# Gated cross-attention with a routed tail: tail scores in 64-row tiles, and five pieces of work placed on GpSimd

### What is the reference?

```python
# 1. cross-attention, 32 heads of 8
q = layernorm(x) @ Wq.T
kv = concat([ctx @ Wk.T, ctx @ Wv.T], -1).reshape(b, m, 32, 8, 2)
k, v = kv[..., 0], kv[..., 1]
q, k = rmsnorm(q), rmsnorm(k)                     # over the 8 of a head
x = x + tanh(g_xattn) * softmax(q @ k.T * 8**-0.5) @ v
# 2. the tail: causal attention of 56 tokens with one shared key and value head
h = layernorm(x)
gating = softmax(h @ W_gate.T)                    # 16 heads, the largest is taken
q, k, v = split(h @ W_qkv.T, 3)                   # each 16 heads of 16
k_shared = k of the chosen head                   # 56 x 16
v_shared = v of the chosen head * its gate
att = softmax(causal(q @ k_shared.T * 16**-0.5))  # 16 heads of 56 x 56
x = x + tanh(g_ffn) * att @ v_shared
```

### What does the change do?

- In the tail the key matrix `ks_bd` has 4 head blocks rather than 8. The score of one pair is cut in 64-row and 64-column tiles of TensorE: `r` picks the rows (and the accumulator bank), `j` the columns. Weights of q are laid out accordingly, and the mask has a copy in the upper 64 rows.
- Layer norm, key repeat and final addition of the tail go from VectorE to GpSimd.
- In the main loop VectorE writes each part of the keys once; GpSimd copies both parts into the other half of `kp`, and the DMA transpose waits for that (`kp_done`).
- `AHEAD_P`, `AHEAD_N`, `AHEAD_T` each grow by one, `kt` and `v9` have one more buffer.

```diff
-KT_BUFS, KP_BUFS, K_BUFS, C_BUFS, R_BUFS = 5, 3, 4, 3, 3
+KT_BUFS, KP_BUFS, K_BUFS, C_BUFS, R_BUFS = 6, 3, 4, 3, 3
-AHEAD_P, AHEAD_N, AHEAD_T = 6, 3, 8
+AHEAD_P, AHEAD_N, AHEAD_T = 7, 4, 9
-VB = 9
+VB = 10
...
-        ks_bd = sb("ks_bd", [P, 2, 8, N])
+        ks_bd = sb("ks_bd", [P, 2, 4, N])
...
         def ffn_gpsimd(pool):
+            def norm_rows(t):
+                pool.wait_ge(nw, (9 if t < PAIRS - 1 else 12) + 3 * CHUNKS)
+                if t > 0:
+                    pool.wait_ge(f_t1, t)
+                nc.gpsimd.tensor_scalar(xn2[:], xs[:, t + 1], mv[:, 1, t, 0:1], rst[:, 1, t:t + 1],
+                                        ALU.subtract, ALU.mult).then_inc(f_xn, 1)
+            def repeat_k(t):
+                pool.wait_ge(f_kv, t + 1)
+                if t > 0:
+                    pool.wait_ge(f_t2, t)
+                nc.gpsimd.tensor_copy(ks_rep[:], kvs[:, 0:1].broadcast_to((P, 8, FD))).then_inc(f_rep, 1)
...
+            def add_out(t):
+                pool.wait_ge(f_yo, t + 1)
+                nc.gpsimd.tensor_tensor(xs[:, t + 1], xs[:, t + 1], yo[:].rearrange("p h d -> p (h d)"), ALU.add
+                                        ).then_inc(f_out, 1)
+            for u in range(-4, PAIRS):
+                if is_tile(u + 4):
+                    norm_rows(u + 4)
+                if is_tile(u + 2):
+                    build_k(u + 2)
+                if is_tile(u + 3):
+                    repeat_k(u + 3)
+                if is_tile(u):
+                    add_out(u)
...
                 for c in range(2):
-                    for mask in range(2):
+                    for r in range(2):
+                        rows = slice(HALF * r, HALF * r + HALF)
                         for j in range(2):
-                            dst = S[HALF * j:HALF * j + HALF, c, 0:8 * N]
-                            if mask:
-                                tail = nc.tensor.matmul(dst, causal[:], spread[:].rearrange("p h k -> p (h k)"),
-                                                        start=False, stop=True)
-                            else:
-                                nc.tensor.matmul(dst, qt2[:, t % 2, c, HALF * j:HALF * j + HALF],
-                                                 ks_bd[:, j].rearrange("p h k -> p (h k)"), start=True, stop=False)
+                            nc.tensor.matmul(S[HALF * j:HALF * j + HALF, r, c * 4 * N:(c + 1) * 4 * N],
+                                             qt2[rows, t % 2, c, HALF * j:HALF * j + HALF],
+                                             ks_bd[rows, j].rearrange("p h k -> p (h k)"), start=(c == 0), stop=False,
+                                             skip_group_check=True)
+                for r in range(2):
+                    rows = slice(HALF * r, HALF * r + HALF)
+                    for j in range(2):
+                        tail = nc.tensor.matmul(S[HALF * j:HALF * j + HALF, r, 0:8 * N], causal[rows],
+                                                spread[rows].rearrange("p h k -> p (h k)"), start=False, stop=True,
+                                                skip_group_check=True)
...
             for T in range(NT):
-                sp.wait_ge(lo_done, T + 1)
+                sp.wait_ge(kp_done, T + 1)
...
-            for u in range(NT // 2):
-                keys_eps(u)
-                keys_rsqrt(u)
+            def keys_repeat(T):
+                pool.wait_ge(lo_done, T + 1)
+                parts = kp[:, T % KP_BUFS]
+                nc.gpsimd.tensor_copy(parts[:, :, 2:4], parts[:, :, 0:2]).then_inc(kp_done, 1)
+            for u in range(NT // 2 + 1):
+                if u < NT // 2:
+                    keys_eps(u)
+                if u > 0:
+                    keys_repeat(2 * u - 2)
+                if u < NT // 2:
+                    keys_rsqrt(u)
+                if u > 0:
+                    keys_repeat(2 * u - 1)
...
-                nc.vector.tensor_copy(kp[:, T % KP_BUFS].rearrange("p h (b a) d -> p h b a d", a=2)[:, :, :, 0], hat
-                                      ).then_inc(hi_done, 1)
+                nc.vector.tensor_copy(kp[:, T % KP_BUFS, :, 0], khat[:]).then_inc(hi_done, 1)
...
-                nc.vector.tensor_tensor(parts[:, :, :, 1], hat, parts[:, :, :, 0], ALU.subtract).then_inc(lo_done, 1)
+                nc.vector.tensor_tensor(parts[:, :, 1], khat[:], parts[:, :, 0], ALU.subtract).then_inc(lo_done, 1)
```

More of the change, by code:

```diff
@@ L63, in gated_attention_kernel @@
         ident16 = sb("ident16", [P, P], F16)
-        mask8 = sb("mask8", [P, 8])
-        causal = sb("causal", [HALF, HALF], BF16)
-        spread = sb("spread", [HALF, 8, N], BF16)
+        mask4 = sb("mask4", [P, 4])
+        causal = sb("causal", [P, HALF], BF16)
+        causal2 = sb("causal2", [P, 2, HALF], BF16)
+        spread = sb("spread", [P, 8, N], BF16)
         gates = sb("gates", [P, 2])
@@ L168, in gated_attention_kernel @@
         newton, khat_done, hi_done, lo_done = map(sem, ("newton", "khat_done", "hi_done", "lo_done"))
+        kp_done = sem("kp_done")
         kt_ready = [sem(f"kt_ready{n}") for n in range(KT_BUFS)]
@@ L183, in gated_attention_kernel @@
             "f_exp"))
-        f_t3, f_pt, f_y, f_ry, f_out, f_stored = map(sem, ("f_t3", "f_pt", "f_y", "f_ry", "f_out", "f_stored"))
+        f_t3, f_pt, f_y, f_ry, f_yo, f_out, f_stored = map(sem, (
+            "f_t3", "f_pt", "f_y", "f_ry", "f_yo", "f_out", "f_stored"))
         def q_steps(eng, step, after_first=None):
@@ L231, in ffn_gpsimd, with build_k @@
         def ffn_gpsimd(pool):
-            def build_k(T):
-                pool.wait_ge(f_kst, T + 1)
+            def norm_rows(t):
[9 more added lines that the diff above has]
+                nc.gpsimd.tensor_copy(ks_rep[:], kvs[:, 0:1].broadcast_to((P, 8, FD))).then_inc(f_rep, 1)
+            def build_k(t):
+                pool.wait_ge(f_kst, t + 1)
                 nc.gpsimd.tensor_tensor(
                     ks_bd[:], ks_t[:].rearrange("p (j o k) -> p j o k", j=2, o=1)[:, :, :, 0:N]
-                    .broadcast_to((P, 2, 8, N)),
-                    mask8[:].rearrange("p (j h o) -> p j h o", j=1, o=1).broadcast_to((P, 2, 8, N)), ALU.mult
+                    .broadcast_to((P, 2, 4, N)),
+                    mask4[:].rearrange("p (j h o) -> p j h o", j=1, o=1).broadcast_to((P, 2, 4, N)), ALU.mult
                 ).then_inc(f_ksb, 1)
-            for t in range(PAIRS):
-                build_k(t)
+            def add_out(t):
[11 more added lines that the diff above has]
+                    add_out(u)
         NORMS = ((0, 0, PAIRS // 2), (0, PAIRS // 2, PAIRS), (1, 0, PAIRS - 1), (1, PAIRS - 1, PAIRS))
@@ L343, in ffn_vector @@
         def ffn_vector(dve):
-            def row(T):
-                return xs[:, bass.ds(T + 1, 1)].rearrange("p o d -> p (o d)")
             def gate(t, T):
@@ L368, in gate @@
                 dve.wait_ge(f_gate, T * 6 + 5)
+                if t > 0:
+                    dve.wait_ge(f_rep, T)
                 nc.vector.tensor_reduce(kvs[:], kvm[:].rearrange("p e h d -> p e d h"), AX.X, ALU.add
@@ L371, in gate @@
                 dve.wait_ge(f_kv, T + 1)
-                nc.vector.tensor_copy(ks_rep[:], kvs[:, 0:1].broadcast_to((P, 8, FD))).then_inc(f_rep, 1)
                 dve.wait_ge(f_gexp, T + 1)
@@ L398, in finish @@
                 nc.vector.reciprocal(ry[:], got[:, :, FD]).then_inc(f_ry, 1)
-                dve.wait_ge(f_ry, T * 2 + 1)
+                dve.wait_ge(f_ry, T + 1)
+                if T > 0:
+                    dve.wait_ge(f_out, T)
                 nc.vector.tensor_tensor(yo[:], got[:, :, 0:FD], ry[:].rearrange("p (h o) -> p h o", o=1)
[L401 to L404, removed]
+                                        .broadcast_to((P, FH, FD)), ALU.mult).then_inc(f_yo, 1)
             def step(u, U):
@@ L408, in step @@
                     centre(u + 1, U + 1)
-                if is_tile(u + 4) and u + 4 > 0:
-                    dve.wait_ge(f_t1, U + 4)
-                    normed(xn2[:], 1, U + 4).then_inc(f_xn, 1)
                 if is_tile(u + 3):
@@ L432, in project2 @@
                 if t > 0:
-                    pe.wait_ge(f_rep, T)
+                    pe.wait_ge(f_kv, T)
                 else:
@@ L483, in weigh2 @@
                 if t > 0:
-                    pe.wait_ge(f_out, T)
+                    pe.wait_ge(f_yo, T)
                 for h in range(8):
@@ L565, in _ @@
                                     pattern=[[-1, P]], channel_multiplier=1).then_inc(s_id, 1)
-            nc.gpsimd.memset(causal[:], 0.0).then_inc(s_id, 1)
+            nc.gpsimd.memset(causal2[:], 0.0).then_inc(s_id, 1)
             pool.wait_ge(s_id, 3)
-            nc.gpsimd.affine_select(out=causal[:], in_=causal[:], compare_op=ALU.is_ge, fill=MASKED, base=0,
-                                    pattern=[[1, HALF]], channel_multiplier=-1).then_inc(s_id, 1)
+            for j in range(2):
```

(30 more changed lines are left out.)

### Where does the old version spend its time?

The page is one execution under the profiler, slowest core; times in us unless marked ns, Lnnn a source line. Parts: engine busy times, 40 slices in busy tenths (PEclk is TensorE's granted clock), DMA queues, the critical chain, the costliest instruction groups (busy, mean ns, idle before and its releaser), DMA issues.

```text
span 1414.2 us, 62978 instructions
## 1 busy us (share of the span) xinstructions
PE 1351.1 (96%) x26218; PEld 961.9 (68%) x26218; DVE 1177.0 (83%) x2828; ACT 1172.4 (83%) x2587; POOL 426.7 (30%) x1187
## 2 busy tenths in 40 slices
PE   3679999999999999999999999999999999979997
PEld 3557777777777777777777777777777777755664
DVE  7868888888888888878888888888888888857996
ACT  2759898998989898989898989898989899873454
POOL 1023333333323333333333333333333333311121
PEclk9999999999999999999999999999999999988999
DMA  5038778878777888887787967877887777840000
GB/s 127 5 73 135 133 129 133 129 132 126 135 129 131 128 134 129 130 120 134 126 133 128 133 129 132 127 136 128 132 135 128 133 129 130 127 73 4 15 18 21
DMA packets 462007, 159.45 MB, mean 113 GB/s; under 512 B 408331, under 2 KB 461723, under 8 KB 461726
## 3 DMA queue, kind: packets, MB, share of 16 engines
q1 hardware_dynamic: 461726, 155.42, 66.6%
HBM read 52.86 MB, written 1.84 MB: 39 GB/s over the span
## 4 chain that ended last, share of the span: by engine, by line
PE 91%; ACT 3%; DVE 2%; DMA 2%; issue 1%; SPq 1%; DVEq 0%; ACTq 0%
PE Y L979 37%; PE PV L1004 23%; PE XC L922 10%; PE S L989 8%; PE XK L1019 2%; PE Y L445 2%; PE S L469 2%; DMA kt<-kp 1%; PE XK L441 1%; PE PV L487 1%; PE S L476 1%; ACT prob L691 1%; DMA wn_kv<-in_L_xattn_Wv_dram 1%; PE S L948 1%; PE S L466 1%
## 5 line engine op out<-in xcount | busy, mean ns | idle before, releaser
L691 ACT ACTIVATE prob<-S 125x896 f32<-125x896 f32 x768 | 666.5, 931 | 4.2 <-PE S L989 4.1
L1004 PE MATMUL PV<-prob,v 125*27 125x168 f32 (+1 forms) x9216 | 372.7, 295 | 0.9 <-ACT prob L691 0.8
L810 DVE COPY kc<-Y 128x256 f32<-128x256 f32 x384 | 163.1, 425 | 140.0 <-ACT ksq L678 137.6
L1004 PEld LDWEIGHTS PV<-prob,v 125*27 125x27 f32 (+1 forms) x9216 | 246.9, 103 | 46.5 <-ACT prob L691 1.3
L979 PE MATMUL Y<-w_hi,cth 128*128 128x512 f32 x768 | 272.8, 436 | 5.2 <-DVE kc L810 5.0
L837 DVE TENSOR_TENSOR kp<-khat,kp 128x512 f16<-128x512 f32 x384 | 266.0, 693 | 13.3
L586 POOL TENSOR_TENSOR kme<-kms,c_eps 128x64 f32<-128x64 f32 x192 | 83.8, 437 | 565.7 <-DVE kms L814 565.7
L979 PE MATMUL Y<-w_hi,ctl 128*128 128x512 f32 x768 | 242.3, 396 | 0.0
L979 PE MATMUL Y<-w_lo,cth 128*128 128x512 f32 x768 | 241.8, 395 | 0.0
L675 ACT COPY v<-Y 128x256 f32<-128x256 f32 x384 | 143.6, 374 | 88.3 <-PE Y L979 88.1
L989 PEld LDWEIGHTS S<-q_t,kt 32*128 32x128 f16 x12288 | 105.6, 91 | 147.4 <-issue 140.9
(11 more groups left out here) (145 smaller groups left out, 1304.1 us busy)
## 6 DMA issues: line engine op xcount, KB each, us to landing
cx<-in_ctx_dram SPq DMA_DIRECT2D x384, 125.0 KB
kt<-kp SPq DMA_TRANSPOSE x384, 3.6
xs<-in_x_dram SPq DMA_DIRECT2D x4, 448.0 KB
out_dram<-xs SPq DMA_DIRECT2D x32, 56.0 KB
wn_qkv<-in_L_ffn_W_qkv_dram SPq DMA_DIRECT2D x1, 768.0 KB, 11.3
xs<-in_x_dram SPq DMA_DIRECT2D x4, 64.0 KB
wn_q<-in_L_xattn_Wq_dram SPq DMA_DIRECT2D x1, 256.0 KB, 7.2
wn_kv<-in_L_xattn_Wk_dram SPq DMA_DIRECT2D x1, 256.0 KB, 8.2
```

The costliest lines, as they stand in the source:

```text
L691: nc.scalar.activation(dst, S[0:MT, 2 * half:2 * half + 2, 0:448], ACT.Exp, scale=DH ** -0.5).then_inc(done, 1)
L810: nc.vector.tensor_copy(kc[:, T % K_BUFS], Y[:, 0:256].rearrange("p (h d) -> p h d", d=DH)).then_inc(y_free, 1)
L1004: tail = nc.tensor.matmul(PV[32 * quad:32 * quad + heads * VW, at * N:(at + heads) * N], v9[0:MT, T % VB, h * VW:(h + heads) * VW], prob[0 ...
```

### How long did it take before?

| what | before |
|---|---|
| time, median of 3 runs | 1414.92 us (1412.79 to 1415.64) |
| the profiled execution: its own time, its span | 1415.99 us, 1414.2 us |
| granted TensorE clock, mean | 0.988 of full speed |
| busy share TensorE, VectorE, ScalarE, GpSimd | 96%, 83%, 83%, 30% |
| 60 to 1280 us (main loop): TensorE, VectorE, GpSimd busy | 1196.27, 1014.38, 392.67 of 1220 us |
| 1340 to 1380 us (tail): TensorE, VectorE, ScalarE, GpSimd busy | 40.00, 38.21, 19.42, 8.45 of 40 us |
| tail, VectorE: addition L403, key repeat L372, mean of one | 425 ns, 227 ns |
| tail, GpSimd: `ks_bd` L234 of 896 columns, mean of one | 1689 ns |
| main loop, GpSimd: 64 columns L586, L593, mean of one | 437 ns, 324 ns |

### What happened to the run time?

Run time went down by 0.71%.

| what | before | after |
|---|---|---|
| time, median | 1415.28 us (4 runs) | 1406.87 us (4 runs) |
| ratio, 95% interval | | 0.9929 (0.9909 to 0.995) |
| the profiled execution: span | 1414.2 us | 1405.1 us |
| first context transpose of the loop, start | 66.20 us | 65.70 us |
| first `score`, start | 95.03 us | 97.19 us |

The kernel became 0.7% faster, but the span hides two opposite movements. Behind the last score it is 18.0 us shorter (149.5 - 131.5). Up to that point it is longer: 2.7 us from the first context transpose to the first score (31.49 against 28.83 us), and 6.7 us from the first score to the last (1176.4 against 1169.7 us). With 0.5 us won before, that is 18.0 + 0.5 - 2.7 - 6.7 = 9.1 us of span.

The account below looks back on a forecast made before the run. The prediction took TensorE to bound the tail, busy all 40 us from 1340 to 1380 us, with VectorE close behind. Its sum was 1414.9 - 15 (tail steps) - 2 (ramps) + 2 (longer start), about 1400 us, between 1392 and 1411.

Parts of the forecast that it names:

- TensorE's scores in the tail: Tail, each step: four tiles working at once cut the scores from 2.40 to about 1.2 us, so each step loses 1.2 us.
- The sum for the tail: Tail: about 13 full steps give 15 us, and the ramps on both sides perhaps 1 to 3 us.
- the ramps: Both sides of the tail's full steps: perhaps 1 to 3 us gained besides the 15 us.
- VectorE does not become the limit: Tail: VectorE, busy 38.21 of 40 us, loses norm, repeat and addition (1.24, 0.23, 0.42 us), more than TensorE loses.
- GpSimd's own work: Tail: with three more operations and its longest halved, GpSimd works an estimated 2.7 us of a 6.6 us step.
- The norm's 1.24 us: Tail, VectorE: it ends just as GpSimd's 1.69 us instruction ends, so part of it looks like waiting for GpSimd.
- GpSimd's copy of the keys as the strongest way to slower: Main loop: holding up VectorE, 0.1 us reaching TensorE in each of 384 tiles adds 38 us; slower had chance 0.09.
- One more step ahead lengthens the start by some 1 to 2 us: Start of the main loop: the greater lead costs some 1 to 2 us, entered in the sum as 2 us.
- yields nothing: Main loop: VectorE sheds about 0.4 us a tile but already idles 0.34 us, and TensorE is 98% busy; no gain.

### Why was the prediction right in its direction and range, and 7 us too low?

The change was forecast at 1400 us, between 1392 and 1411; it took 1406.87 us where the kernel before took 1415.28, a ratio of 0.9929 (0.9909 to 0.995).

**The main cause of the gain was forecast: TensorE's scores in the tail.** The argument was that TensorE fills the tail and that four 64x64 tiles side by side leave 1.2 us of the scores' 2.40 us. They took 1.11 us, and the step went from 7.76 to 6.57 us. The sum for the tail was 15 us for 13 steps and 1 to 3 us for the ramps; measured, the tail is 18.0 us shorter, and 18.1 us shorter from its first score to its last. With the score tiles alone in the kernel before, that stretch was 13.1 us shorter and the whole took 0.9887 (0.9853 to 0.9921) of the time before.

**VectorE does not become the limit: right, with a nuance.** Taking norm, repeat and addition off VectorE, alone, in the kernel before, left the step at 7.76 us and the time at 1.0013 (0.9998 to 1.0028) of before. Behind the score tiles it is what keeps VectorE from becoming the limit: with the score tiles alone the step is 6.96 us and VectorE sets it, with both it is 6.57 us and TensorE sets it. From the first tail score to the last that is 101.25 against 96.25 us, 5.0 of the 18.1 us. GpSimd's own work was put at 2.7 us of a step and is 3.16 us, which cost nothing, as it still waits for its inputs.

**The norm's 1.24 us was partly waiting for GpSimd: right.** Where GpSimd's instruction had ended before it, the same norm took 0.41 us. The Trainium skill's "GPSIMD Engine Reference", section "Specifications", says that GpSimd shares its SBUF interfaces with VectorE, with contention for VectorE instructions in a 2-port performance mode or with two SBUF inputs; the trace agrees that some VectorE instructions are held, with 1.24 against 0.41 us, but no run shows that this one is of either kind.

**GpSimd's copy of the keys as the strongest way to slower: it did not come.** The copy takes 0.61 us a tile. It does hold VectorE up a little: the product that norms the keys takes 456 to 466 ns in the four kernels with the copy and 423 to 432 ns in the four without it, some 0.03 us a tile. But VectorE still idled 0.67 us before its key copy, and ordinary steps of the loop kept 2.98 us. With the copy in place and the lead put back, the steps at which a new batch entry begins took 4.88 and 2.98 us, as in the kernel before.

**The step that failed was "One more step ahead lengthens the start by some 1 to 2 us", as the whole cost of the greater lead, beside a main loop that "yields nothing".** The start grew by 2.7 us, from 28.83 to 31.49 us between the loop's first context transpose and its first score. The larger cost was not seen at all: with a lead of 7 rather than 6 steps ScalarE's key estimate, made in every second step, falls into the even steps, and there it stands just in front of the copy of the accumulator, for which TensorE waits, at every batch entry's first step. The step at such a boundary takes 0.27 us more at 15 of them (5.15 against 4.88 us) and 0.35 us more at 15 others (3.33 against 2.98 us): what these 30 steps take beyond the usual 2.98 us sums to 37.9 us, against 28.5 us in a kernel that differs only in making that estimate one step later, behind the copy: some 9.4 us. The range held because it was wide enough for a cost that was not in the sum.

Three runs show this cause. With the greater lead alone the kernel before became 0.4% slower (1.0043, 1.0024 to 1.0062) and showed the same boundary steps of 5.15 and 3.33 us, without any copy of the keys on GpSimd; with only the estimate moved behind the copy, at the changed kernel's lead, they went back to 4.88 and 2.98 us, and the kernel took 0.9896 of the time before, not 0.9929; and with a lead of 8 steps, greater still but even, they were 4.88 and 2.98 us too, at 0.9892. The intervals of these last two ratios (0.9881 to 0.991 and 0.9876 to 0.9909) touch that of the changed kernel (0.9909 to 0.995), so it is the steps, not the totals, that show this cause.

**A term on the other side was missed too.** The greater lead gives the transposes of the keys one more step to land. With the changed kernel's lead put back by one step TensorE's weight loads waited 13.8 us for them in 20 places, and what the steps away from the boundaries took beyond 2.98 us summed to 7.8 us; in the changed kernel it sums to 0.9 us, and its table of waits has no such row. So the lead's net cost is smaller than 9.4 + 2.7 us: by the ratios about 6 us in the kernel before, and about 6 us in the changed kernel. The wait does not come from GpSimd's copy of the keys: with the small lead and no such copy it was 6.6 us in 12 places (the kernel before), 12.0 us in 20 (the score tiles alone) and 14.5 us in 25 (norm, repeat and addition on GpSimd alone), and the steps' sum 1.5, 4.5 and 4.6 us. Whether the copy adds to it, as 7.8 against 4.6 us may suggest, is open: each is one profile, and those without the copy differ by 3 us among themselves.

The account of the changed kernel, by the profiles: 18.0 us won in the tail, 0.5 us before the loop; 9.4 us less 1.9 us by which the boundary steps of the kernel before exceed 28.5 us, and less 0.9 us in its late steps and the last steps, which is 6.7 us, lost in the loop; 2.7 us lost at its start: 9.1 us. Of the 1.9 us, 1.57 us are one step, at tile 170: a transpose landed late there, TensorE waited 0.79 us for it, and the granted clock was 0.67 and 0.50 in the next two stretches of 2 us. So this too is a cost of the small lead.

### What carries over to other kernels?

When a pipeline's lead changes, look up every piece of work that is tied to the parity or to the remainder of the step number, and see what it now stands in front of on its engine; a piece of half a microsecond that costs nothing in one step costs at every boundary in the next. Take a lead that keeps the old parity, or put the rare, urgent copy ahead of the routine work. And where one engine is full and the next is at 95%, relieve the full one first: here the other's relief was worth nothing alone (a step of 7.76 us as before) and 5.0 us behind the first.

### What did the runs show of the hardware that was not expected?

- Four 64x64 float32 tiles streamed 16 instructions of 224 columns in 0.81 us where two half-array tiles took 0.88 us for 4 instructions of 448; the bfloat16 mask went from twice 0.31 us to once 0.30 us.
- The part ahead of the main loop moves by up to 3.5 us between profiles. The first context transpose began between 65.70 and 69.22 us. The same eight matmuls of a projection of q take 1.99 us or up to 3.78 us. In the profile of the kernel before the first projection took 3.78 us and the second 1.99; in that of the kernel after they took 1.99 and 3.49 us; both began the loop near 66 us. In four others, those with the greater lead alone, the lead put back, the lead of 8, 5, 10 and the estimate moved, both were slow (3.78 and 3.44 to 3.64 us), and the loop began 2.4 to 3.5 us later. For the second projection this goes with TensorE's granted clock: in the kernel after it fell to 0.73 of the 2.4 GHz from 30 to 34 us, that is to the level of 1.2 GHz in part of that stretch, and in the kernel before it was 1.00. For the first it does not: the profile of the kernel before has 1.00 from 22 to 27 us, where the eight matmuls took 3.78 us. Why is open. Stages are therefore compared here from the first context transpose on.
- The ends of the tail move likewise: with the same new tail, the time behind the last score was 128.8 us with a granted clock of 0.99 from 1400 to 1406 us, and 131.5 us with 0.50.
- VectorE's cast of the keys to float16 took 431 ns for 512 columns and 299 ns for 256: halving what it writes saved 132 ns, less than a third. The subtraction behind it went from 693 to 428 ns.
